# Sums by partition: the rows of seven arrays renumbered, six of them loaded and added whole

## The chip, the core and the metric

The kernel runs on one core of one Trainium2 chip. The metric is the device time of one execution in microseconds, the median of several runs. In the rows, PE is TensorE, DVE is VectorE, ACT is ScalarE, POOL is GpSimd and SP is SyncE, which here issues most of the transfers.

## The reference

A vision tower of depth one: 32 images of 96x96 are cut into 36 patches each, embedded to 256 numbers, given a class token, and passed through one attention and one mixture of experts. The part that matters here is the end:

```python
h = h + _L0_attn_ref(_layernorm(h), ...)          # 32 x 37 tokens of 256
h = h + _L0_ffn_ref(_layernorm(h), ...)

# in _L0_ffn_ref, per token
routed = jnp.einsum('te,teh->th', cw, eo)         # 6 chosen experts of 32, weighted
shared = silu(x @ shared_w_gate) * (x @ shared_w_up) @ shared_w_down
anchor = jnp.einsum('tl,tlh->th', acw, ao)        # 1 anchor expert of 16
out = routed + shared + ANCHOR_ALPHA * anchor
```

So every token receives seven rows of 256 numbers from the experts (six routed, one anchor), and these seven are added to `h`, which by then holds the residual and the shared expert.

## The kernel before, in words

The 1184 tokens stand as `NT` = 11 tiles of up to `TT` = 111 tokens, one token to a partition. `h` is an array in SBUF of 128 partitions by 11 tiles by 256 numbers.

The front of the kernel (embedding, attention, routing, shared expert) works block by block through these tiles. Then the tokens are sorted by expert: GpSimd scatters their rows into the array `rows_d` in HBM (L459), and SyncE fetches `XT` = 112 tiles of 128 sorted rows from it, one after the other (`load_rows`, L414). For each, TensorE transposes the rows (L814), multiplies up (L825) and down (L840), with ScalarE and VectorE between.

The results go to HBM again. `sums_d` is an array of rows of 256 numbers. It holds seven arrays of sums, one for each choice that a token has (`CHOICES` = 7). GpSimd scatters every finished tile of results there with an indirect transfer (`send`, L485), 66 of them, each row to the row number that VectorE and GpSimd worked out for it (`token_row`, `to_rows`, `choice_rows`). In the kernel before, choice c has a stretch of `CHOICE_ROWS` = 1240 rows of its own, and in it partition p has its 11 tiles' rows in sequence.

The end of the kernel brings the seven arrays back and adds them. `parts` (a view of the tile `W`) has 112 partitions by 7 arrays by 11 tiles by 256. `load_part(c)` (L416 to L421) loads choice c in the pieces of tiles that `PIECES` gives; array 0 of `parts` is the anchors', arrays 1 to 6 the six choices'. SyncE issues the anchors' load 16 tiles ahead of the last one, and the other six when the last scatter has landed (L430). VectorE waits for each piece and adds it to `h` (L1628), in the order of the arrays; after each array but the last, its next add waits for a semaphore, `dchain`, which the array's last add raises (`step`). Each add of the last array raises `fin_ok`, and on each of these SyncE issues the store of that piece of `h` (L436).

Two more transfers at the start fill rows of `sums_d` that no scatter writes (L387, L388).

What decides the order at the end is the order in which SyncE issues its transfers, and the order of the adds as they are written.

Of the kernel before, what the change touches and what calls it, by code (L numbers as in the profile page):

```python
# [33 lines left out]
TP = 112  # L34
TILES = [TT] * (IMAGES // 3) + [IMAGES % 3 * SEQ]
NT = len(TILES)
# [8 lines left out]
EXPERTS, GROUPS, TOPK = 32, 4, 6  # L45
# [3 lines left out]
CHOICES = TOPK + 1  # L49
# [14 lines left out]
TO_ROW = EXPERTS + 1  # L64
ROW = ALPHA_COL + 1 + TO_ROW
SUM_ROWS = NT * TP
CHOICE_ROWS = SUM_ROWS + 8
SPARE_ROW = CHOICES * CHOICE_ROWS

ROWS_PACKED = -(-TOKENS * TOPK // P)  # L70
LAST_FILLED = TOKENS * TOPK % P
# [23 lines left out]
def sums_before(i):  # L95
    return sum(summed(k) for k in range(i))
# [16 lines left out]
EARLY_COLS = 19482  # L113
TRI4 = 3 * LISTS
SMALL = TRI4 + 23
PIECES = [[(0, 4), (4, 8), (8, NT)]] * (CHOICES - 1) + [[(0, 4), (4, 7), (7, 9), (9, 10), (10, NT)]]
assert KINDS.count("F") == FULL and KINDS.count("M") == MIXED and KINDS.count("X") == EXTRAS
assert all(KINDS[:i].count("X") >= min(EXTRAS, INDEX[i] + 1) for i in range(XT) if KINDS[i] == "M")
assert FULL * D <= ANCHOR_COLS and XT <= P
# [4 lines left out]
def build(nc, pt, wt, posr, brow, wqkv, wo, wg1, wg2, lnwb, gwt, gbias, sgu, sd, wx,  # L124
          ident_c, cmask_c, turn_c, parity_c, cs_c, before_c, small_c, out):
    with ExitStack() as ctx:
        def sb(name, shape, dt=F32):
            return ctx.enter_context(nc.sbuf_tensor(name, shape, dt))

        def sem(name):  # L130
            return ctx.enter_context(nc.semaphore(name))
# [88 lines left out]
        token_row = sb("token_row", [P, 2, NT], I32)  # L220
# [25 lines left out]
        base = sb("base", [P, LISTS])  # L246
# [31 lines left out]
        parts = W[0:TP, 0:CHOICES * NT * D].rearrange("p (c t d) -> p c t d", c=CHOICES, t=NT)  # L278
# [3 lines left out]
        rows_d = nc.dram_tensor("rows_d", [DUMMY_ROW + 2 * P, ROW], F32).ap()  # L282
        sums_d = nc.dram_tensor("sums_d", [SPARE_ROW + P, D], F32).ap()

# [26 lines left out]
        meta_ok, acc_ok, ring_ok, ids_ok, spared = sem("meta_ok"), sem("acc_ok"), sem("ring_ok"), sem("ids_ok"), sem("spared")  # L311
        sent_anchor, sent_full, sent_mixed = sem("sent_anchor"), sem("sent_full"), sem("sent_mixed")
        fin_ld = [[sem(f"fin_ld{c}_{q}") for q in range(len(PIECES[c]))] for c in range(CHOICES)]
        fin_ok, out_st = sem("fin_ok"), sem("out_st")
# [34 lines left out]
        def _(sp):  # L349
# [31 lines left out]

            for half in range(2):
                sp.dma_start(rows_d[DUMMY_ROW + half * P:DUMMY_ROW + (half + 1) * P, :], padrow[:, :]).then_inc(ini_d, 16)
            of_choice = sums_d[0:SPARE_ROW, :].rearrange("(c r) d -> r c d", r=CHOICE_ROWS)[1:SUM_ROWS + 1, :, :]
            of_choice = of_choice.rearrange("(p t) c d -> p c t d", t=NT)
            n = TILES[-1]
            sp.dma_start(of_choice[n:TP, :, NT - 1, :], padrow[n:TP, 0:D].unsqueeze(1).to_broadcast([TP - n, CHOICES, D])).then_inc(ini_d, 16)  # L387
            sp.dma_start(of_choice[TT:TP, :, 0:NT - 1, :].rearrange("p c t d -> p c (t d)"),  # L388
# [6 lines left out]
            for p in range(LATE_PIECES):  # L395
                width = -(-(late[2] - late[1]) // LATE_PIECES)
                lo = late[1] + p * width
                hi = min(lo + width, late[2])
# [16 lines left out]

            def load_part(c):  # L416

                by_partition = sums_d[c * CHOICE_ROWS + 1:c * CHOICE_ROWS + 1 + SUM_ROWS, :].rearrange("(p t) n -> p t n", t=NT)
                k = c + 1 if c < TOPK else 0
                for q, (lo, hi) in enumerate(PIECES[k]):  # L420
                    sp.dma_start(parts[:, k, lo:hi, :], by_partition[:, lo:hi, :]).then_inc(fin_ld[k][q], 16)  # L421

            for i in range(XT):
                load_rows(i)
# [6 lines left out]
            for c in range(TOPK):  # L431
                load_part(c)
            out_v = out.rearrange("(p t) n -> p t n", t=NT)
            for q, (lo, hi) in enumerate(PIECES[-1]):
                sp.wait_ge(fin_ok, q + 1)
                sp.dma_start(out_v[:, lo:hi, :], h[0:TP, lo:hi, :]).then_inc(out_st, 16)  # L436
            sp.wait_ge(out_st, 16 * len(PIECES[-1]))

        @block.gpsimd
        def _(pool):  # L440
            pool.memset(ones[:, :], 1.0).then_inc(ini, 1)
            pool.memset(padrow[:, :], 0.0).then_inc(ini, 1)
            pool.memset(xrow[:, :, ALPHA_COL:ALPHA_COL + 1], ANCHOR_ALPHA)
            pool.iota(token_row[:, 0, :], pattern=[[1, NT]], base=1 - CHOICE_ROWS, channel_multiplier=NT)
            pool.iota(token_row[:, 1, :], pattern=[[1, NT]], base=1 + TOPK * CHOICE_ROWS, channel_multiplier=NT).then_inc(ids_ok, 1)
            pool.wait_ge(ids_ok, 1)
            pool.tensor_copy(to_rows[:, :], token_row[:, 0, :]).then_inc(ini, 1)
            pool.tensor_copy(xrow[:, :, ROW - 1], token_row[:, 1, :]).then_inc(ini, 1)
            pool.memset(h[:, :, :], 0.0).then_inc(ini, 1)
            pool.memset(v_pad[:, :, :, :], 0.0).then_inc(ini, 1)  # L450
            pool.memset(ring[:, :], 0.0).then_inc(ring_ok, 1)
            pool.wait_ge(ini, 6)
            pool.wait_ge(empty, 32)

            def scatter(t, choices, done):

                n = TILES[t]
                for j in choices:
                    pool.indirect_dma_start(rows_d, bass.IndirectOffsetOnAxis(ap=slot[0:n, t, j:j + 1], axis=0),  # L459
                                            xrow[0:n, t, :], None).then_inc(done, 16)  # L460

            for b, tiles in enumerate(BLOCKS[:-2]):
                pool.wait_ge(slot_ok, b + 1)
                for t in tiles:
                    scatter(t, [0], scat_anchor)
                for t in tiles:
                    scatter(t, range(1, CHOICES), scat)
            pool.wait_ge(slot_ok, NB - 1)
            for t in BLOCKS[-2]:
                scatter(t, [0], scat_anchor)  # L470
            scatter(NT - 3, [1], scat)
            pool.wait_ge(slot_ok, NB)
            scatter(NT - 1, [0], scat_anchor)
            for t in range(NT - 3, NT):
                scatter(t, range(2 if t == NT - 3 else 1, CHOICES), scat)

            pool.wait_ge(hs_ok, NB)
            pool.memset(spent[:, 0:until_scattered], 0.0).then_inc(mixed_zero, 1)
            pool.wait_ge(scat_anchor, 16 * NT)
            pool.wait_ge(scat, 16 * NT * TOPK)  # L480
            pool.wait_ge(ini_d, 16 * 4)
            pool.memset(spent[:, until_scattered:MIXED * RING], 0.0).then_inc(mixed_zero, 1)

            def send(rows, src, done):
                pool.indirect_dma_start(sums_d, bass.IndirectOffsetOnAxis(ap=rows, axis=0), src, None).then_inc(done, 16)  # L485

            for t in range(ANCHOR_PACKED):
                pool.wait_ge(acc_ok, min(t + ANCHORS, ANCHOR_TILES))
                if t == ANCHOR_PACKED - 1:
                    pool.wait_ge(spared, 1)  # L490
                send(ring_rows[:, t * RING + D:(t + 1) * RING], ring[:, t * RING:t * RING + D], sent_anchor)
            for i in range(FIRST_ROUTED, XT):
                k = INDEX[i]
                if KINDS[i] == "F":
                    pool.wait_ge(Y_ok, k + 1)
                    send(tok_full[:, k:k + 1], Y[:, k, :], sent_full)
                if KINDS[i] == "M":
                    pool.wait_ge(acc_ok, sums_before(i) + 1)
                    if k == MIXED - 1:
                        pool.wait_ge(spared, 2)  # L500
                    send(mixed_rows[:, k * RING + D:(k + 1) * RING], mixed[:, k * RING:k * RING + D], sent_mixed)

        @block.tensor
        def _(pe):
# [136 lines left out]
            def second_transposes(b):  # L641
                pe.wait_ge(x2_ok, BLOCKS[b][-1] + 1)
                if b:
                    pe.wait_ge(slot_ok, b)
                for t in BLOCKS[b]:
                    (_, at), n = within(b, t), TILES[t]
                    for k in range(KC):
                        m = pe.transpose(B[1][:, k * BT + at:k * BT + at + n], xrow[0:n, t, k * P:(k + 1) * P], ident[0:n, 0:n])
                m.then_inc(x2T_ps, 1)
# [368 lines left out]
        def _(dve):  # L1018
# [146 lines left out]
            def choice_rows(b):  # L1165
                t0, k, n = BLOCKS[b][0], len(BLOCKS[b]), TT
                to = xrow[0:n, t0:t0 + k, ALPHA_COL + 1:ALPHA_COL + TO_ROW]
                dve.scalar_tensor_tensor(to, to, float(CHOICE_ROWS),
                                         to_rows[0:n, t0:t0 + k].unsqueeze(2).to_broadcast([n, k, EXPERTS]), ALU.mult, ALU.add)

            def choose(b):
# [16 lines left out]
            def choose_and_attend(b, c):  # L1188
# [24 lines left out]
                until(here)  # L1213
                here = guarded_sums(b)
                choice_rows(b)
                until(other)
                other = root_better(0, 1)
# [407 lines left out]
            for c in range(CHOICES):  # L1625
                for q, (lo, hi) in enumerate(PIECES[c]):
                    dve.wait_ge(fin_ld[c][q], 16)
# [43 lines left out]
def constants():  # L1671
# [24 lines left out]
    small[:, TRI4 + 21] = last  # L1696
    small[:, TRI4 + 20] = SPARE_ROW + row
    small[:, TRI4 + 22] = [ANCHOR_COLS if i < XT and KINDS[i] != "A" else 0 for i in row]
# [19 lines left out]
```

## Time and profile before

| | us |
|---|---|
| median of 3 runs | 429.94 |
| lowest, highest | 425.55, 434.78 |
| the profiled execution's own time | 429.65 |
| its span in the trace | 427.8 |

The profiled execution lies 0.29 us below the median, and 1.85 us of it lie outside the span. Times in the rows count from the span's start. TensorE is busy for 351.2 us of the span (82%), VectorE for 278.5 us (65%).

### The profile page before, as it was taken

The numbers are of one execution on the slowest core, as the hardware profiler recorded it, in microseconds if no ns is written. First come the engines' busy times: TensorE is split into PE (matmuls) and PEld (weight loads), VectorE is DVE, ScalarE is ACT, GpSimd is POOL, SyncE is SP. The second block draws the span as 40 slices with busy tenths as digits, with TensorE's granted clock in tenths as the row PEclk, the third lists the DMA queues.
The fourth block names the chain that finished last, engine by engine and source line by source line (L and its number), as shares of the span: only waits on it lengthen the run. The fifth ranks groups of instructions, "written<-read, shape, count | busy, mean of one in ns | idle before, by whom it ended". The sixth has DMA issues, their size and how long they took to land.

```text
span 427.8 us, 8817 instructions
## 1 busy us (share of the span) xinstructions
PE 351.2 (82%) x2552; PEld 304.0 (71%) x2552; DVE 278.5 (65%) x1171; ACT 188.6 (44%) x471; POOL 182.8 (43%) x159
## 2 busy tenths in 40 slices
PE   5899999989899869872989899999999999992000
PEld 3686978778697756761767689999999999991000
DVE  0365789979798774788357675555466665664675
ACT  1143153532435223310157557777877777770000
POOL 6000000588878758668862344443423344342000
PEclk9899999999999895986889989999999999997555
DMA  8899999986497533695654545555555559523998
GB/s 231 278 332 334 326 323 322 428 287 125 116 377 183 109 70 83 171 391 152 149 161 124 170 143 169 165 175 160 159 158 155 163 159 287 166 89 109 265 266 235
DMA packets 55823, 88.44 MB, mean 207 GB/s; under 512 B 16145, under 2 KB 46521, under 8 KB 55513
## 3 DMA queue, kind: packets, MB, share of 16 engines
q1 hardware_dynamic: 38192, 67.66, 51.3%
q0 software_dynamic: 16720, 19.48, 17.0%
q10 hardware_dynamic: 864, 0.73, 0.6%
q8 instruction: 21, 0.34, 0.3%
q14 instruction: 26, 0.21, 0.2%
HBM read 50.62 MB, written 37.09 MB: 205 GB/s over the span
## 4 chain that ended last, share of the span: by engine, by line
PE 61%; DVE 19%; DMA 7%; issue 4%; ACT 3%; SPq 3%; DVEq 2%; another core or an unknown queue 1%; POOLq 0%; ACTq 0%
PE B L825 20%; PE B L840 12%; PE B L814 5%; DMA W<-sums_d 5%; PE B L516 5%; PE B L551 3%; PE B L634 2%; PE B L620 2%; PE B L600 2%; DMA W<-in_wg 2%; PE B L705 2%; DVEq L319 2%; SPq L421 2%; PE B L658 1%; DVE stats L1037 1%
## 5 line engine op out<-in xcount | busy, mean ns | idle before, releaser
L459 POOL DMA_INDIRECT rows_d<-spent,slot x77 | 105.0, 1364 | 104.5 <-issue 92.7
L825 PEld LDWEIGHTS B<-e_sb,UPW 128*128 128x128 f32 x796 | 106.0, 194 | 11.1 <-issue 4.6
L825 PE MATMUL B<-e_sb,UPW 128*128 128x128 f32 x796 | 109.4, 278 | 1.5 <-ACT UPW L983 0.7
L840 PE MATMUL B<-W,e_sb 128*128 x224 | 70.4, 397 | 3.7 <-DVE e_sb L1599 3.5
L1599 DVE TENSOR_TENSOR e_sb<-e_sb,B 128x128 f32<-128x128 f32 (+1 forms) x112 | 32.3, 288 | 62.1 <-ACT e_sb L992 37.0
L983 ACT COPY UPW<-W 128x512 f32 (+1 forms) x112 | 63.9, 570 | 18.1 <-issue 10.0
L485 POOL DMA_INDIRECT sums_d<-spent x32 | 31.2, 976 | 48.6 <-DVE spent L1591 45.1
L992 ACT ACTIVATE e_sb<-B 128x128 f32<-128x128 f32 (+1 forms) x112 | 30.8, 275 | 34.3 <-PE B L825 27.8
L814 PE MATMUL B<-ident,e_sb 128*128 128x128 f32 x224 | 43.5, 277 | 0.3 <-DMA e_sb<-rows_d 0.3
L840 PEld LDWEIGHTS B<-W,e_sb 128*128 128x128 f32 x224 | 34.4, 194 | 7.4 <-issue 5.6
L516 PE MATMUL B<-W 128*111 128x256 f32 (+1 forms) x132 | 34.9, 413 | 4.7 <-DMA W<-in_pt 4.6
L485 POOL DMA_INDIRECT sums_d<-W,tok_full x24 | 23.2, 967 | 30.4 <-ACT W L997 27.6
L987 ACT COPY e_sb<-B 128x256 f32<-128x256 f32 x88 | 32.2, 366 | 2.2 <-PE B L814 2.1
L1591 DVE SCALAR_TENSOR_TENSOR spent<-B,wcol,spent 128x256 f32<-128x256 f32 (+1 forms) x63 | 30.4, 482 | 4.1 <-PE B L840 3.0
L516 PEld LDWEIGHTS B<-W 128*111 128x111 f32 (+1 forms) x132 | 23.8, 188 | 12.7 <-DMA W<-in_pt 5.6
L1628 DVE TENSOR_TENSOR h<-h,W 112x1024 f32<-112x1024 f32 (+3 forms) x23 | 23.6, 1049 | 11.3 <-DMA W<-sums_d 10.9
L814 PEld LDWEIGHTS B<-ident,e_sb 128*128 128x128 f32 x224 | 28.5, 144 | 0.8 <-DMA e_sb<-rows_d 0.7
L1291 DVE TENSOR_TENSOR e_sb<-B,spent 111x444 f32<-111x444 f32 (+1 forms) x44 | 23.6, 597 | 4.1 <-PE B L600 4.1
L1568 DVE TENSOR_TENSOR wcol<-e_sb,turn 128x1 f32<-128x1 f32 x112 | 17.1, 152 | 5.2 <-PE B L814 5.0
L600 PE MATMUL B<-W 32*111 32x222 f32 (+1 forms) x176 | 15.5, 369 | 4.6 <-ACT W L911 4.6
L608 PE MATMUL B<-spent 128*128 128x256 f32 x70 | 18.8, 418 | 0.0
L485 POOL DMA_INDIRECT sums_d<-ring x10 | 9.7, 971 | 20.9 <-DVE ring L1591 18.4
(250 smaller groups left out, 539.4 us busy)
## 6 DMA issues: line engine op xcount, KB each, us to landing
e_sb<-rows_d SPq DMA_DIRECT2D x112, 161.0 KB
rows_d<-spent SPq DMA_DIRECT2D x2, 7728.0 KB, 44.8
W<-in_wx SPq DMA_DIRECT2D x1, 6643.0 KB
W<-sums_d SPq DMA_DIRECT2D x13, 448.0 KB, 12.2
W<-in_wx SPq DMA_DIRECT2D x10, 516.5 KB
W<-in_wx SPq DMA_DIRECT2D x1, 4576.0 KB
W<-in_pt SPq DMA_DIRECT2D x4, 666.0 KB, 7.3
W<-sums_d SPq DMA_DIRECT2D x7, 336.0 KB, 13.1
```

Source lines behind the costliest of these rows:

```text
L459: pool.indirect_dma_start(rows_d, bass.IndirectOffsetOnAxis(ap=slot[0:n, t, j:j + 1], axis=0), xrow[0:n, t, :], None).then_inc(done, 16)
L485: pool.indirect_dma_start(sums_d, bass.IndirectOffsetOnAxis(ap=rows, axis=0), src, None).then_inc(done, 16)
L516: m = pe.matmul(B[0][0:TILES[t], i * D:(i + 1) * D], patch_view(b)[:, c, at:at + TILES[t]], w_patch[:, c, :], start=c == 0, stop=c == PC - 1)
L600: m = pe.matmul(B[4 + r][0:n, 2 * k * n:2 * (k + 1) * n], qk[strip, KC + k, at:at + n], q_two[strip, :, k, at:at + n], start=True, stop=True)
L814: m = pe.transpose(B[i % 2][:, k * P:(k + 1) * P], G[:, i % GB, k * P:(k + 1) * P], ident[:, :])
L825: mm = pe.matmul(B[2 + i % 2][:, m * P:(m + 1) * P], UPW[:, i % 2, at:at + P], GT[:, i % 2, k, :], start=k == 0, stop=k == KC - 1)
L840: pe.matmul(B[6 + i % 2][:, 0:D], hid[:, i % 2, :], weights, start=True, stop=True).then_inc(D_ps, 1)
L983: act.copy(UPW[:, i % 2, 0:n], W[:, bass.ds(e, size)][:, 0:n]).then_inc(upw_ok, 1)
L987: act.copy(GT[:, i % 2, :, :].rearrange("p k s -> p (k s)"), B[i % 2][:, 0:D]).then_inc(gt_by[True], 1)
L992: act.activation(S[0:n, i % 2, :], B[2 + i % 2][0:n, 0:P], ACT.Silu).then_inc(silu_ok, 1)
L1591: dve.scalar_tensor_tensor(sums, B[6 + i % 2][:, 0:D], wcol[:, i:i + 1], sums, ALU.mult, ALU.add).then_inc(acc_ok, 1)
L1599: dve.tensor_tensor(out[0:n, i % 2, :], S[0:n, i % 2, :], ups, ALU.mult).then_inc(H_ok, 1)
```

## The change

The rows of `sums_d` are numbered partition by partition: partition p has a stretch of `OWN_ROWS` = 77 rows, in it each choice 11 rows, one for each tile. The row of partition p, choice c, tile t is 1 + 77 p + 11 c + t, where it was 1 + 1240 c + 11 p + t. The 11 rows of one choice and one partition lie in sequence either way (11,264 bytes). The numbers that the row numbers are made from change; the instructions that make them do not.

`PIECES` makes one piece of each array but the last. The last one (choice 5, array 6) keeps its five pieces.

```diff
 SUM_ROWS = NT * TP
-CHOICE_ROWS = SUM_ROWS + 8
-SPARE_ROW = CHOICES * CHOICE_ROWS
+OWN_ROWS = CHOICES * NT
+SPARE_ROW = TP * OWN_ROWS + 8
...
-PIECES = [[(0, 4), (4, 8), (8, NT)]] * (CHOICES - 1) + [[(0, 4), (4, 7), (7, 9), (9, 10), (10, NT)]]
+PIECES = [[(0, NT)]] * (CHOICES - 1) + [[(0, 4), (4, 7), (7, 9), (9, 10), (10, NT)]]
...
-            of_choice = sums_d[0:SPARE_ROW, :].rearrange("(c r) d -> r c d", r=CHOICE_ROWS)[1:SUM_ROWS + 1, :, :]
-            of_choice = of_choice.rearrange("(p t) c d -> p c t d", t=NT)
+            of_choice = sums_d[1:1 + TP * OWN_ROWS, :].rearrange("(p c t) d -> p c t d", c=CHOICES, t=NT)
...
-                by_partition = sums_d[c * CHOICE_ROWS + 1:c * CHOICE_ROWS + 1 + SUM_ROWS, :].rearrange("(p t) n -> p t n", t=NT)
                 k = c + 1 if c < TOPK else 0
                 for q, (lo, hi) in enumerate(PIECES[k]):
-                    sp.dma_start(parts[:, k, lo:hi, :], by_partition[:, lo:hi, :]).then_inc(fin_ld[k][q], 16)
+                    sp.dma_start(parts[:, k, lo:hi, :], of_choice[:, c, lo:hi, :]).then_inc(fin_ld[k][q], 16)
...
-            pool.iota(token_row[:, 0, :], pattern=[[1, NT]], base=1 - CHOICE_ROWS, channel_multiplier=NT)
+            pool.iota(token_row[:, 0, :], pattern=[[1, NT]], base=1 - NT, channel_multiplier=OWN_ROWS)
...
-                dve.scalar_tensor_tensor(to, to, float(CHOICE_ROWS),
+                dve.scalar_tensor_tensor(to, to, float(NT),
```

SyncE's queue at the end of the program, before: from the last piece of array 4 on to the first store (`W` is where `parts` lies, a size is partitions by numbers).

```order
L421 DMA W<-sums_d 112x768
L421 DMA W<-sums_d 112x1024 x2
L421 DMA W<-sums_d 112x768
L421 DMA W<-sums_d 112x1024
L421 DMA W<-sums_d 112x768
L421 DMA W<-sums_d 112x512
L421 DMA W<-sums_d 112x256 x2
L436 DMA out_h<-h 112x1024 [waits fin_ok]
```

The same queue now, from the first load after the last scatter on to the first store.

```order
L419 DMA W<-sums_d 112x2816 [waits sent_mixed,D_ps]
L419 DMA W<-sums_d 112x2816 x4
L419 DMA W<-sums_d 112x1024
L419 DMA W<-sums_d 112x768
L419 DMA W<-sums_d 112x512
L419 DMA W<-sums_d 112x256 x2
L434 DMA out_h<-h 112x1024 [waits fin_ok]
```

Behind the last scatter there are ten loads where there were twenty, and each of arrays 1 to 5 is one of them.

VectorE at the end of the program, before: the adds of arrays 4 (second and third pieces), 5 and 6; `fin_ld5_2` is the landing of array 5's piece 2.

```order
L1628 TENSOR_TENSOR h<-h,W 112x1024 [waits fin_ld4_1]
L1628 TENSOR_TENSOR h<-h,W 112x768 [waits fin_ld4_2]
L1628 TENSOR_TENSOR h<-h,W 112x1024 [waits fin_ld5_0,dchain]
L1628 TENSOR_TENSOR h<-h,W 112x1024 [waits fin_ld5_1]
L1628 TENSOR_TENSOR h<-h,W 112x768 [waits fin_ld5_2]
L1628 TENSOR_TENSOR h<-h,W 112x1024 [waits fin_ld6_0,dchain]
L1628 TENSOR_TENSOR h<-h,W 112x768 [waits fin_ld6_1]
L1628 TENSOR_TENSOR h<-h,W 112x512 [waits fin_ld6_2]
L1628 TENSOR_TENSOR h<-h,W 112x256 [waits fin_ld6_3]
L1628 TENSOR_TENSOR h<-h,W 112x256 [waits fin_ld6_4]
```

The same stretch now.

```order
L1626 TENSOR_TENSOR h<-h,W 112x2816 [waits fin_ld4_0,dchain]
L1626 TENSOR_TENSOR h<-h,W 112x2816 [waits fin_ld5_0,dchain]
L1626 TENSOR_TENSOR h<-h,W 112x1024 [waits fin_ld6_0,dchain]
L1626 TENSOR_TENSOR h<-h,W 112x768 [waits fin_ld6_1]
L1626 TENSOR_TENSOR h<-h,W 112x512 [waits fin_ld6_2]
L1626 TENSOR_TENSOR h<-h,W 112x256 [waits fin_ld6_3]
L1626 TENSOR_TENSOR h<-h,W 112x256 [waits fin_ld6_4]
```

An add of arrays 0 to 5 covers all 2816 numbers of a partition and waits for the landing of the whole array. The five adds of array 6 stand as before. TensorE and ScalarE have the same rows as before, GpSimd too, but for the length of `sums_d`.

## Rows read from the trace of the kernel before

**Rows 1.** The page's chain that ended last, shares by line.

```profile
PE 61%; DVE 19%; DMA 7%; issue 4%; ACT 3%; SPq 3%; DVEq 2%; another core or an unknown queue 1%; POOLq 0%; ACTq 0%
```

**Rows 2.** The same chain in order of time, from 386 us (start, us, what).

```profile
387.41 0.71 PE B L840 x2
...
389.70 2.67 DMA sums_d<-spent
...
392.43 0.34 SPq L421
...
399.70 20.66 DMA W<-sums_d
...
420.45 2.69 DVE h L1628 x3
```

**Rows 3.** Timeline, 385 to 429 us (start, length, engine, line; idle before it and releaser).

```profile
388.86 3.22 DVE L1628 TENSOR_TENSOR h<-h,W 112x1024 f32<-112x1024 f32 x3
...
392.43 14.12 SPq L421 DMA_DIRECT2D W<-sums_d  x20
396.88 1.23 DVE L1628 TENSOR_TENSOR h<-h,W 112x1024 f32<-112x1024 f32 x1 [4.80 <-DMA W<-sums_d]
398.43 2.32 DVE L1628 TENSOR_TENSOR h<-h,W 112x1024 f32<-112x1024 f32 x2 [0.32 <-DMA W<-sums_d]
401.68 1.23 DVE L1628 TENSOR_TENSOR h<-h,W 112x1024 f32<-112x1024 f32 x1 [0.93 <-DMA W<-sums_d]
...
415.89 1.23 DVE L1628 TENSOR_TENSOR h<-h,W 112x1024 f32<-112x1024 f32 x1 [0.91 <-DMA W<-sums_d]
417.46 2.22 DVE L1628 TENSOR_TENSOR h<-h,W 112x1024 f32<-112x1024 f32 x2 [0.34 <-DMA W<-sums_d]
420.45 3.37 DVE L1628 TENSOR_TENSOR h<-h,W 112x1024 f32<-112x1024 f32 x5 [0.77 <-DMA W<-sums_d]
421.70 3.65 SPq L436 DMA_DIRECT2D out_h<-h  x5
```

**Rows 4.** VectorE's timeline from 419 us: the last add of array 5.

```profile
418.72 0.96 DVE L1628 TENSOR_TENSOR h<-h,W 112x768 f32<-112x768 f32 x1
```

**Rows 5.** VectorE's groups by shape, 388 to 428 us (busy us, mean ns, idle before).

```profile
L1628 DVE TENSOR_TENSOR h<-h,W 112x1024 f32<-112x1024 f32 x13 | 15.8, 1224 | 10.9 <-DMA W<-sums_d 10.9
L1628 DVE TENSOR_TENSOR h<-h,W 112x768 f32<-112x768 f32 x7 | 6.7, 956 | 0.4
L1628 DVE TENSOR_TENSOR h<-h,W 112x256 f32<-112x256 f32 x2 | 0.8, 419 | 0.0
```

**Rows 6.** Busy time by stretch (stretch; us; each engine; PEclk, DMA share, GB/s).

```profile
182.00:192.00 10.00, 7.74 (x31) 6.28 (x30) 8.95 (x57) 1.13 (x3) 6.28 (x5) 0.83 1.03 393
350.00:360.00 10.00, 10.00 (x79) 9.64 (x78) 6.13 (x28) 7.32 (x20) 3.88 (x4) 1.00 0.80 230
...
394.00:396.00 2.00, 0.00 (x0) 0.00 (x0) 0.00 (x0) 0.00 (x0) 0.00 (x0) 0.50 0.99 307
...
396.00:420.00 24.00, 0.00 (x0) 0.00 (x0) 17.04 (x15) 0.00 (x0) 0.00 (x0) 0.50 1.03 267
```

**Rows 7.** Transfers issued, 391 to 428 us (KB each, median us to landing).

```profile
W<-sums_d SPq DMA_DIRECT2D x11, 448.0 KB, 12.2
W<-sums_d SPq DMA_DIRECT2D x6, 336.0 KB, 14.6
```

**Rows 8.** Transfers issued, 180 to 193 us.

```profile
W<-in_wx SPq DMA_DIRECT2D x4, 516.5 KB
```

**Rows 9.** SyncE's timeline, 352 to 356 us, the anchors' load between tiles' loads.

```profile
352.73 0.33 SPq L414 DMA_DIRECT2D e_sb<-rows_d  x1
353.17 1.33 SPq L421 DMA_DIRECT2D W<-sums_d  x3
355.04 1.27 SPq L414 DMA_DIRECT2D e_sb<-rows_d  x2
```

More of the change, by code:

```diff
@@ L443, in _ @@
             pool.memset(xrow[:, :, ALPHA_COL:ALPHA_COL + 1], ANCHOR_ALPHA)
-            pool.iota(token_row[:, 0, :], pattern=[[1, NT]], base=1 - CHOICE_ROWS, channel_multiplier=NT)
-            pool.iota(token_row[:, 1, :], pattern=[[1, NT]], base=1 + TOPK * CHOICE_ROWS, channel_multiplier=NT).then_inc(ids_ok, 1)
+            pool.iota(token_row[:, 0, :], pattern=[[1, NT]], base=1 - NT, channel_multiplier=OWN_ROWS)
+            pool.iota(token_row[:, 1, :], pattern=[[1, NT]], base=1 + TOPK * NT, channel_multiplier=OWN_ROWS).then_inc(ids_ok, 1)
             pool.wait_ge(ids_ok, 1)
```

## The prediction

> **What bounds the kernel now.** The chain that ended last comes first. It is TensorE's for 61% of the span [rows 1], and nothing of that is touched: the change acts on the end alone, so the second view is the same chain in order of time from 386 us [rows 2]. TensorE's last product starts at 387.41, the last scatter into `sums_d` is issued at 389.70 and takes 2.67 us to land, SyncE's first load follows at 392.43, and from 399.70 on the chain is one long wait on a load, 20.66 us, until VectorE's adds of the last array. So the end is bound by bringing six arrays back, not by adding them. The third view, the timeline of that stretch [rows 3], shows how the two engage: VectorE adds a piece, sits idle for 0.3 to 0.9 us until the next piece lands, adds again. Array 1's first add starts at 396.88, array 2's at 401.68: an array every 4.7 us or so (401.68 to 420.45 is four arrays, 4.69 us each). The fourth view gives the transfers' pace: from 396 to 420 us they move 267 GB/s with a DMA share of 1.03, so the queues have no gap that a transfer could be saved from [rows 6]. One array is 112 x 11 KB = 1.26 MB, and 1.26 MB at 267 GB/s is 4.72 us, the period that the adds show. An array's three adds take 2 x 1.224 + 0.956 = 3.40 us [rows 5], less than the 4.7 us in which the next one lands.
>
> **What the change removes.** Ten of the twenty loads behind the last scatter, two of the three anchors' loads, and twelve of 23 adds. SyncE spends 14.12 us on issuing twenty loads, 392.43 to 406.55 [rows 3], while the pieces take 12.2 to 14.6 us in the median from issue to landing [rows 7]: the issues run far ahead of the data, so ten fewer are worth nothing. They cost nothing either, since the first issue stands where it stood.
>
> An add of 2816 numbers is priced by the slope of the shapes in the trace: from 256 to 1024 numbers it rises from 419 to 1224 ns, 1.05 ns a number [rows 5], so 1224 + 1792 x 1.05 = 3.10 us, 0.30 us less than three pieces. For arrays 0 to 4 this lies under the wait for the next array (3.10 against 4.72 us), and is worth nothing. Array 0 is added from 388.86 on, long before array 1 lands, so that it is also covered.
>
> **What the change adds.** Array 5 is the last that is loaded whole, and its add can't begin before its last byte has landed. Now its pieces are added while the rest of it still lands: the third piece starts at 418.72 [rows 4], right when the add ahead of it is done (417.46 + 1.22) and about when it has landed (the second piece landed at about 417.4, and 336 KB at 267 GB/s are 1.29 us more, 418.7). After the change the whole add of 3.10 us starts at that point, 418.7, and ends at 421.8. Array 6's first add, which waits for it, starts at 421.84 instead of 420.45 [rows 3]: **+1.4 us**. By then array 6's pieces have landed, or land as fast as they are added; in the trace the five adds run back to back too, 3.37 us. The stores follow these adds: the first is issued at 421.70, when the first add is done, and the span ends 6.1 us later, so that the whole delay reaches the end. Had the cover been wider (an array's period of 4.72 us over an add of 3.10) it would not help: this add lies behind the last byte of its array, and only 1.72 us of transfer (448 KB at 267 GB/s) for array 6's first piece lie beside it.
>
> **The pace of the transfers.** This is the disputed term, since no row of before shows a load of 11 KB to a partition from this array. With rows of 3 and 4 KB, five arrays of 6.31 MB take 23.6 us at 267 GB/s. The nearest rows on either side: the first two microseconds of the same loads run at 307 GB/s, which for five arrays would be 20.6 us, 3.0 us less; the stretch from 350 to 360, where loads and scatters of several kinds mix, runs at 230, which would be 27.4 us, 3.8 us more [rows 6]. I take no change of pace: the nearest row is that of the very same loads, the bytes, the 112 partitions and the number of engines are the same, and a DMA share of 1.03 says that the engines are moving data all the time rather than starting transfers. The rows of the weights' loads say the same from the other side: pieces of 516.5 KB [rows 8], 4.1 KB to a partition and 128 partitions, move at 393 GB/s beside scatters [rows 6]. So short rows alone do not hold the pace down to 267.
>
> A rule of the Trainium skill speaks here for the change: DMA: Bandwidth & Descriptors, in Rules for kernel authors, asks for 128 partitions and at least 1 MiB per DMA where bandwidth is wanted. The change gives it the second half (1.26 MB in place of 0.46) and not the first. The 393 GB/s of 0.53 MB pieces are a measurement against that second half, where transfers are queued one behind another.
>
> **What only moves.** The scatters are as many, with other addresses; each puts the same rows of 1 KB into HBM. The one that matters is the last, 2.67 us [rows 2]; I take it as it is, with 0.3 us either way. SyncE's anchors' load in the middle takes 1.33 us for three issues [rows 9]; one takes a third. TensorE is busy for 10.00 of 10.00 us around it [rows 6], with tiles loaded six ahead, so the 0.9 us are worth nothing. Should one load of 1.26 MB hold up the next tiles' loads in the queue, it does so as three loads of together the same size do now.
>
> **The sum**, against the profiled execution's own 429.65 us: 429.65 + 1.4 = 431.05, so **431.0 us**. The median of the runs lies 0.3 us above that execution, which is within what the runs differ.
>
> **Rivals.** First, the pace does rise with the longer rows, to the 393 GB/s of the weights' loads. Then an array lands every 3.21 us, and the adds (3.10 us and some 0.04 for the semaphore) are nearly the bound. The add of array 1's first piece starts at 396.88 [rows 3]; its other 0.80 MB take 2.04 us more at that pace, so that array 1 has landed at 398.9 and array 5, four periods later, at 411.8. Its add ends at 414.9, and array 6's first add starts there instead of at 420.45: -5.5 us, 424.1 us. For it: the first two microseconds at 307 show that these loads can go faster. Against it: the weights' rows, which are no longer than before. A part of the way, 307 GB/s, gives -3.0 + 1.4, 428.0 us.
>
> Second, and on the slower side, the pace falls with the new distances. One place decides: where the loads read from. Two partitions' rows of one choice lie 11 KB apart now, and 77 KB after. Were the pace the 230 GB/s of the mixed stretch, the five arrays would take 3.8 us more, and with the 1.4 us the time would be 434.9 us. It decides between no change and slower by 2% (438.5 us) at about 211 GB/s, where six arrays of 7.57 MB take 35.8 us in place of 28.4. Against it: the weights are read at distances of 128 KB from one partition to the next (a row of `W_COLS` = 32,768 numbers) at 393 GB/s. [...]
>
> Third, the change doesn't do what it says: a load of 112x2816 could be moved in shorter rows after all. The order of instructions shows one transfer for each array and one add, and even in rows of 1 KB it would be the pace that suffers, as in the second rival.
>
> **How the numbers follow.** The forecast (same pace, the whole add exposed) has 0.73, the faster pace in whole or in part 0.14, the slower pace 0.11, the third 0.02. The range starts from the bounds of the pace, 428.0 and 434.9 us. The runs before differ by -1.0% to +1.1% of their median, and the faster pace reaches down to 424.1, so I widen it to 425.5 to 436.0. About 2% is what a measurement of this kernel can tell from no change; 421.3 and 438.5 us are these bounds. No rival reaches the lower one; with the spread of the runs I give it 0.03. Slower by over 2% needs a pace under 211 GB/s, 0.04. The rest, 0.93, is no change.
>
> **What would show it.** In the profile after, VectorE's adds of 112x2816 should take 3.1 us each and stand 4.7 us apart, with some 1.6 us of idle time ahead of each; the last of them should start at about 418.7 and array 6's first add 3.1 us later with no wait for a load, then five adds back to back, and the span should end 6.1 us after the first store's issue, at about 429. The stretch from 396 to 418 should show 267 GB/s. The prediction is wrong if the arrays land at another period than 4.7 us, or if array 6's first add still waits for its load.

## The result, and the profile after

| | before | changed |
|---|---|---|
| median of 42 runs each, us | 429.73 | 431.42 |
| ratio, 95% interval | | 1.006, 1.0035 to 1.0086 |
| span of the profiled execution, us | 427.8 | 428.7 |

The changed kernel is a little slower: no change by the 2% bound, but clear of zero. This ratio and those below compare fast runs alone, those within 1.5% of the fastest of their kernel, so that it is not the quotient of the two medians. The end of the chain that ended last, in order of time, answers to [rows 2].

```profile
387.63 0.71 PE B L838 x2
...
389.92 4.54 DMA sums_d<-spent
...
394.52 0.33 SPq L419
...
396.40 21.88 DMA W<-sums_d
...
418.38 3.10 DVE h L1626
...
421.50 1.23 DVE h L1626
...
423.60 1.27 DVE h L1626 x3
```

Three things differ. The last scatter, issued at 389.92, holds the chain for 4.54 us where it held it for 2.67. The wait on the loads ends at 418.38, earlier than the 420.45 of before although the loads started later. And behind it stands a whole add, 3.10 us, before array 6's adds. The timeline of the same stretch shows where each comes from.

```profile
389.08 3.08 DVE L1626 TENSOR_TENSOR h<-h,W 112x2816 f32<-112x2816 f32 x1
389.92 3.09 POOL L483 DMA_INDIRECT sums_d<-spent  x1 [0.79 <-DVE spent L1602]
394.52 4.73 SPq L419 DMA_DIRECT2D W<-sums_d  x10
401.27 3.09 DVE L1626 TENSOR_TENSOR h<-h,W 112x2816 f32<-112x2816 f32 x1 [9.11 <-DMA W<-sums_d]
405.64 3.09 DVE L1626 TENSOR_TENSOR h<-h,W 112x2816 f32<-112x2816 f32 x1 [1.28 <-DMA W<-sums_d]
...
418.38 6.49 DVE L1626 TENSOR_TENSOR h<-h,W 112x2816 f32<-112x2816 f32 x6 [1.13 <-DMA W<-sums_d]
422.76 3.71 SPq L434 DMA_DIRECT2D out_h<-h  x5
```

GpSimd's issue of the last scatter took 3.09 us, with VectorE's add of array 0 running from 389.08 to 392.16 across it. In the kernel before it took 1.22 us:

```profile
387.94 0.97 POOL L485 DMA_INDIRECT sums_d<-spent  x1 [1.70 <-DVE spent L1591]
389.70 1.22 POOL L485 DMA_INDIRECT sums_d<-spent  x1 [0.79 <-DVE spent L1604]
```

There the first add of array 0 ended at 388.86 + 1.23 = 390.09 and the issue at 390.92; now the add ends at 392.16 and the issue at 393.01. Both times the issue ends 0.83 to 0.85 us behind the end of the add that was running when it began; the scatter ahead, with no long add beside it, took 0.97.

The pace of the loads, to be held against [rows 6]:

```profile
396.00:418.00 22.00, 0.00 (x0) 0.00 (x0) 12.37 (x4) 0.00 (x0) 0.00 (x0) 0.50 0.99 292
```

292 GB/s instead of 267, an array every 4.28 us (401.27 to 418.38 is four) instead of 4.69. From TensorE's last product on, the account of the two profiles is:

| stretch, us | before | changed | difference |
|---|---|---|---|
| last product to the first load's issue | 5.02 | 6.89 | +1.87 |
| first load's issue to the add of array 5's last or only piece | 26.29 | 23.86 | -2.43 |
| from there to array 6's first add | 1.73 | 3.12 | +1.39 |
| from there to the end | 7.35 | 7.20 | -0.15 |
| sum | 40.39 | 41.07 | +0.68 |

The product itself starts 0.22 us later, which makes the 0.9 us between the spans. Runs of one kernel differ by 2% and more; over the profiles below that product starts anywhere from 384.7 to 392.0 us (one case apart). So the experiments are compared by the stretch from the product to the end, and by their ratio to the kernel before where they were timed. Each diff is against the changed kernel.

### The profile page after: what moved, and what is told of

It reads as the page before. It is cut to its first block, busy times and chain, and to the rows that moved or that the text cites. A ratio compares the mean times of both kernels' runs of the same rounds, so it can differ in the third digit from the quotient of the medians.

```text
span 428.7 us, 8793 instructions
## 1 busy us (share of the span) xinstructions
PE 348.9 (81%) x2552; PEld 303.0 (71%) x2552; DVE 277.2 (65%) x1159; ACT 189.2 (44%) x471; POOL 186.0 (43%) x159
## 4 chain that ended last, share of the span: by engine, by line
PE 61%; DVE 19%; DMA 8%; issue 4%; ACT 3%; DVEq 2%; SPq 1%; POOLq 0%
PE B L823 20%; PE B L838 12%; PE B L812 5%; DMA W<-sums_d 5%; PE B L514 4%; PE B L549 3%; PE B L632 2%; DMA W<-in_wg 2%; PE B L618 2%; DVEq L319 2%; PE B L598 2%; PE B L703 2%; PE B L656 1%; DVE h L1626 1%; DMA sums_d<-spent 1%
## 5 line engine op out<-in xcount | busy, mean ns | idle before, releaser
L457 POOL DMA_INDIRECT rows_d<-spent,slot x77 | 106.1, 1378 | 102.4 <-issue 93.3
L483 POOL DMA_INDIRECT sums_d<-spent x32 | 33.2, 1038 | 48.5 <-DVE spent L1589 46.6
L514 PE MATMUL B<-W 128*111 128x256 f32 (+1 forms) x132 | 33.4, 398 | 5.6 <-DMA W<-in_pt 5.4
L514 PEld LDWEIGHTS B<-W 128*111 128x111 f32 (+1 forms) x132 | 22.6, 179 | 13.2 <-DMA W<-in_pt 6.7
L1626 DVE TENSOR_TENSOR h<-h,W 112x2816 f32<-112x2816 f32 (+4 forms) x11 | 21.9, 2022 | 13.9 <-DMA W<-sums_d 13.8
L1289 DVE TENSOR_TENSOR e_sb<-B,spent 111x444 f32<-111x444 f32 (+1 forms) x44 | 23.6, 597 | 4.1 <-PE B L598 4.1
```

Of the source, the lines that this page charges most:

```text
L514: m = pe.matmul(B[0][0:TILES[t], i * D:(i + 1) * D], patch_view(b)[:, c, at:at + TILES[t]], w_patch[:, c, :], start=c == 0, stop=c == PC - 1)
L1626: m = dve.tensor_tensor(h[0:TP, lo:hi, :], h[0:TP, lo:hi, :], parts[:, c, lo:hi, :], ALU.add)
```

## The experiments

The theory: VectorE's add of array 0 holds up the last scatter's issue; the pace rose because rows are longer, or because they lie further apart; the whole add of array 5 lies bare. The rival on the first point: the new addresses slow the last scatter.

**1. The anchors' array in three pieces again.**

```diff
-PIECES = [[(0, NT)]] * (CHOICES - 1) + [...]
+PIECES = [[(0, 4), (4, 8), (8, NT)]] + [[(0, NT)]] * (CHOICES - 2) + [...]
```

> The changed kernel with the anchors' array (array 0) loaded and added in three pieces again. If GpSimd's last scatter is held up until the add that VectorE has begun ends (the theory), its issue takes about 1.2 us instead of 3.09 and SyncE's first load behind it starts 1.9 us earlier, near 392.6; the end comes 1.9 us earlier, span about 426.8. If the new row numbers make the last scatter slow (the rival), its issue still takes about 3.1 us and the span stays at 428.7.

```profile
391.74 3.22 DVE L1626 TENSOR_TENSOR h<-h,W 112x1024 f32<-112x1024 f32 x3
392.58 1.22 POOL L483 DMA_INDIRECT sums_d<-spent  x1 [0.79 <-DVE spent L1602]
395.31 4.71 SPq L419 DMA_DIRECT2D W<-sums_d  x10
```

The timeline has the issue at 1.22 us with the new addresses. TensorE's last product began at 390.29 here, so the first load follows it by 5.02 us, as before. The rival of the addresses is out. The stretch is 39.81 us (41.07 in the changed kernel), with an array every 4.35 us; the ratio is 0.999 (0.995 to 1.003). Of the 1.9 us that were forecast for the end 1.26 arrived: counted from the product the first load did come 1.87 us earlier, but from it to array 5's add it took 24.33 us instead of 23.86. The span, 430.1, did not come out as forecast, because the product was late.

**2. Only the anchors' array whole.**

```diff
-PIECES = [[(0, NT)]] * (CHOICES - 1) + [...]
+PIECES = [[(0, NT)]] + [[(0, 4), (4, 8), (8, NT)]] * (CHOICES - 2) + [...]
```

> Rows by partition, only the anchors' array loaded and added whole, arrays 1 to 5 in three pieces. By the theory (the add of array 0 holds up the last scatter) the issue takes 3.09 us as in the changed kernel and the first load starts 1.9 us later than in the kernel before, with nothing gained behind it: the slowest version, about 429.7 us of span. By the rival that the whole arrays 1 to 5 are the cause, the issue takes 1.2 us and the span is that of the kernel before, 427.8.

```profile
387.94 3.08 DVE L1626 TENSOR_TENSOR h<-h,W 112x2816 f32<-112x2816 f32 x1
388.78 3.09 POOL L483 DMA_INDIRECT sums_d<-spent  x1 [0.79 <-DVE spent L1602]
393.38 13.24 SPq L419 DMA_DIRECT2D W<-sums_d  x20
```

The issue takes 3.09 us again, and the first load comes 6.89 us behind the product (386.49), as in the changed kernel. That one whole add does it. What I had wrong is that nothing would be gained behind it: with the loads in pieces of 3 and 4 KB an array lands every 4.31 us, so the stretch is 40.21 us; ratio 0.999 (0.993 to 1.005). From 396 to 416 us these loads move 292 GB/s, as in the changed kernel: the long rows are not what raised the pace.

**3. The numbering alone**, all pieces as before, timed, and profiled twice.

```diff
-PIECES = [[(0, NT)]] * (CHOICES - 1) + [...]
+PIECES = [[(0, 4), (4, 8), (8, NT)]] * (CHOICES - 1) + [...]
```

> Rows by partition, all arrays in the pieces of the kernel before: the renumbering alone. If the pace rose from 267 to 292 GB/s because of rows of 11 KB, this run shows 267 again, an array every 4.7 us, the last scatter's issue at 1.2 us and a span of 427.8, as before. If the distance of 77 KB between partitions is what raised the pace, it shows an array every 4.3 us and a span about 2 us shorter than before. If the new numbers slow the last scatter, its issue takes 3.1 us.

> Rows by partition, in the pieces of the kernel before, profiled again. It had an array every 4.52 us, and the kernel with the same loads behind a later start had 4.31; the kernel before had 4.69 and 4.71. If the numbering by partition alone raises the pace, this stays under 4.6; if it is chance, it may show 4.7.

An array every 4.52 us in the first profile (282 GB/s), every 4.34 in the second (288 GB/s); the issue 1.22 us both times. The stretch is 39.11 and 38.30 us, 1.3 to 2.3 us shorter than before, and 2.0 to 2.8 us shorter than in the changed kernel: at the end, the renumbering gains and the whole arrays lose. The ratio to the kernel before, 0.9997 (0.995 to 1.005), has too wide an interval to show a gain of this size. The second profile's stretch of windows:

```profile
397.00:417.00 20.00, 0.00 (x0) 0.00 (x0) 14.52 (x13) 0.00 (x0) 0.00 (x0) 0.50 1.03 288
```

**4. Whole arrays, by choice**, a partition's rows 12 KB apart, also profiled twice. `PIECES` stays as in the changed kernel.

```diff
-OWN_ROWS = CHOICES * NT
-SPARE_ROW = TP * OWN_ROWS + 8
+STEP = NT + 1
+CHOICE_ROWS = STEP * TP + 8
+SPARE_ROW = CHOICES * CHOICE_ROWS
...
```

> Rows by choice as in the kernel before, but with a partition's rows 12 KB apart instead of 11, so that a whole array still goes as 112 rows of 11 KB; arrays 0 to 5 loaded and added whole. If the length of the rows raised the pace, it shows an array every 4.3 us, 292 GB/s, and a span of 428.7 like the changed kernel. If the distance of 77 KB did, it shows an array every 4.7 us and a span of about 430.8.

> Rows by choice, 12 KB apart, whole arrays, profiled again. It had an array every 4.49 us. If whole rows alone raise the pace, it stays between 4.4 and 4.6, under the 4.7 of the kernel before and over the 4.3 of the changed kernel; if it is chance, it may show 4.3 or 4.7.

An array every 4.49 us, then every 4.88. The issue takes 3.09 us in both, with the old order of the arrays: once more the add and not the address. The stretch is 43.04 and 44.86 us, and the ratio 1.013 (1.006 to 1.020): whole arrays without the new numbering are slower than the kernel before; whether by less than 2% the interval leaves open. The window of the second profile:

```profile
396.00:416.00 20.00, 0.00 (x0) 0.00 (x0) 10.40 (x4) 0.00 (x0) 0.00 (x0) 0.50 1.01 264
```

**5. The kernel before, once more.**

> The kernel before, unchanged, profiled once more: how far the pace of its loads repeats. So far an array lands every 4.69 us in the kernel before, every 4.52 and 4.31 in the two runs with rows by partition in pieces, every 4.28 and 4.35 in those with whole arrays, every 4.49 with whole arrays by choice. If the layout sets the pace, this shows 4.7 again. If the pace differs from run to run by itself, it may show anything from 4.3 to 4.7, and then nothing of the difference between before and after may be put down to the change.

An array every 4.71 us, 268 GB/s from 394 to 416 us, the stretch 40.55 us. So the kernel before repeats its pace; the two pairs of experiments 3 and 4 do so less well. Taking all profiles of 112 partitions: by choice 4.69, 4.71, 4.49, 4.88 us an array; by partition 4.28 to 4.52 in seven profiles (those of 1 to 3, the changed kernel, 6 and 7). Within the latter, pieces have 4.31, 4.52 and 4.34, whole arrays 4.28, 4.35, 4.36 and 4.49: the row's length shows nothing. One run by choice (4.49) reaches into the other group. Counted from the first load's issue the groups do not touch. With the arrays in pieces, array 6's first add starts 28.02 and 28.05 us behind it by choice, and 25.86 to 26.67 by partition; with whole arrays, array 5's add starts 25.68 and 27.58 us behind it by choice, and 23.86 to 24.33 by partition. So the difference is the numbering's, some 0.3 us an array, and its size is known only roughly. Which part of the numbering makes it, the 77 KB between partitions or something that changes along with them, is not shown.

**6. VectorE waits for the last scatters before it adds array 0.**

```diff
+            dve.wait_ge(sent_mixed, 16 * MIXED)
             for c in range(CHOICES):
```

> The changed kernel, but VectorE waits for the landing of the last scatters before it adds array 0. If the add of array 0 is what holds up the last scatter's issue, the issue now takes 0.97 us like all others, with no add beside it (it took 1.22 with a short add, 3.09 with a long one), the first load starts 2.1 us earlier counted from TensorE's last product (4.8 us after it instead of 6.9), and the stretch from that product to the end falls from 41.1 to about 39.0 us. If something else makes that issue long, it stays at 3.1 and 41.

```profile
392.38 0.97 POOL L483 DMA_INDIRECT sums_d<-spent  x1 [0.79 <-DVE spent L1602]
394.82 3.09 DVE L1627 TENSOR_TENSOR h<-h,W 112x2816 f32<-112x2816 f32 x1 [3.20 <-DMA sums_d<-spent]
394.86 4.71 SPq L419 DMA_DIRECT2D W<-sums_d  x10
```

0.97 us with no add beside it, and the first load 4.77 us behind the product (390.09), as forecast; the stretch is 39.41 us, where 39.0 were forecast. The ratio, 1.001 (0.997 to 1.005), does not resolve it.

**7. The same, with array 5 in pieces.**

```diff
-PIECES = [[(0, NT)]] * (CHOICES - 1) + [...]
+PIECES = [[(0, NT)]] * (CHOICES - 2) + [[(0, 4), (4, 8), (8, NT)]] + [...]
```

> The same, and array 5 in its three pieces again, so that only arrays 0 to 4 are whole. If the whole add of array 5 lies bare at the end (the +1.4 us of the prediction), the wait of array 6's first add goes back to a load, and the stretch from TensorE's last product to the end falls by 1.4 us more, to about 37.6 us. If the last load would have been waited for anyway, it stays at 39.0.

```profile
410.93 3.10 DVE h L1627
414.06 3.24 DVE h L1627 x3
417.32 2.69 DVE h L1627 x3
```

The stretch is 38.95 us: half a microsecond less, not 1.4. The chain shows why: array 4's whole add now starts at 410.93, and array 5's three adds and array 6's five stand behind it without a wait for a load. The bare add has moved one array ahead. From array 4's add to the end it took 13.77 us, and 14.64 in experiment 6, so that the pieces of array 5 gave 0.87 us; the loads up to that add took 0.40 us longer here (20.40 us from the first issue against 20.00). The ratio is 0.996 (0.993 to 0.9996).

**8. Arrays of 128 partitions.**

```diff
-TP = 112
+TP = 128
```

> The changed kernel with arrays of 128 partitions instead of 112 (16 partitions more of zeros, that are loaded, added and stored too: 14% more bytes in these transfers; the transfer that fills them at the start grows from 1 to 17 partitions). If 112 partitions are what holds the pace at 267 to 295 GB/s, it rises to about 390 as in the weights' loads of 128 partitions: an array of 1.44 MB every 3.7 us instead of 4.28, and the stretch from TensorE's last product to the end falls by some 3 us to 38. If reading these rows from HBM holds it, the pace stays at 295 GB/s, an array every 4.9 us, and the stretch grows to about 44 us.

```profile
432.00:448.00 16.00, 0.00 (x0) 0.00 (x0) 10.98 (x4) 0.00 (x0) 0.00 (x0) 0.50 1.00 422
```

From 432 to 448 us, the pace rises to 422 GB/s: an array of 1.44 MB every 3.38 us, and the stretch falls to 36.12 us although 14% more bytes move. But the kernel is slower, 1.078 (1.073 to 1.082), because TensorE's last product comes at 423.38 us. The table of waits shows where the front lost it:

```profile
POOL rows_d L457 <- issue: 146.4, 76, 73.6
...
PE B L812 <- DMA e_sb<-rows_d: 36.5, 2, 36.2
```

GpSimd's scatters of token rows stood still for 146.4 us in total (93.3 in the changed kernel), and TensorE waited 36.2 us for its first tiles. Most of the difference is one stop in GpSimd's timeline, where the changed kernel has 0.30 us between two scatters:

```profile
165.03 1.36 POOL L457 DMA_INDIRECT rows_d<-spent,slot  x1 [40.71 <-issue]
```

The filling transfer had grown from 1 partition to 17.

**9. 128 partitions put right**, whole arrays and pieces. The 16 added partitions are filled by a transfer of their own, VectorE waits as in 6; arrays 0 to 4 are whole and 5 in pieces, or all in pieces.

```diff
-TP = 112
+TP = 128
-            sp.dma_start(of_choice[TT:TP, ...
+            for lo, hi in ((TT, 112), (112, TP)):
+                sp.dma_start(of_choice[lo:hi, ...
```

> Arrays of 128 partitions, with the zeros of the 16 added partitions written by a transfer of their own; VectorE waits for the last scatters before array 0's add; arrays 0 to 4 whole, 5 in three pieces, 6 in five. If the late start of the run with 128 partitions came from the filling transfer of 17 partitions alone, TensorE's last product starts at 385 to 390 us again. Then the parts add up: first load 4.8 us behind that product, array 1 about 5.9 us after its issue, an array every 3.4 us, so that array 6's first add starts at 25.4 us and the stretch from the product to the end is about 32 us instead of 40.4 before: some 8 us less, 421.6 us, a ratio of 0.98. If the 128 partitions delay the front in another way, the product stays late and the gain is lost.

> The same, but arrays 0 to 5 in the three pieces of the kernel before. If the number of partitions sets the pace and the length of a row does not, an array again lands every 3.4 us, and VectorE, whose three adds of an array take 3.40 us, is as long as the loads: the stretch is about 0 to 1 us longer than with whole arrays. If rows of 11 KB are needed for the pace, an array lands every 4 us or more, and the stretch is some 2.5 us longer.

The product is back at 387.83 and 391.95 us. With whole arrays the stretch is 33.77 us and the ratio 0.993 (0.989 to 0.997), with pieces 32.95 us and 0.993 (0.989 to 0.997). VectorE's timeline of the whole arrays, and then of the pieces:

```profile
398.30 3.09 DVE L1628 TENSOR_TENSOR h<-h,W 128x2816 f32<-128x2816 f32 x1 [2.64 <-DMA W<-sums_d]
401.69 3.09 DVE L1628 TENSOR_TENSOR h<-h,W 128x2816 f32<-128x2816 f32 x1 [0.30 <-DMA W<-sums_d]
...
408.46 9.76 DVE L1628 TENSOR_TENSOR h<-h,W 128x2816 f32<-128x2816 f32 x9 [0.30 <-DMA W<-sums_d]
```

```profile
400.49 3.31 DVE L1628 TENSOR_TENSOR h<-h,W 128x1024 f32<-128x1024 f32 x3 [0.57 <-DMA W<-sums_d]
404.01 3.30 DVE L1628 TENSOR_TENSOR h<-h,W 128x1024 f32<-128x1024 f32 x3 [0.22 <-DMA W<-sums_d]
...
418.18 3.37 DVE L1628 TENSOR_TENSOR h<-h,W 128x1024 f32<-128x1024 f32 x5 [0.24 <-DMA W<-sums_d]
```

For the whole arrays 32 us and a ratio of 0.98 were forecast. Array 6's first add came 27.02 us behind the product instead of 25.4: array 4's whole add (408.46) and array 5's three follow one another without a wait for a load, as in experiment 7. Now VectorE and the loads are about equal, 0.2 to 0.3 us of idle time an array. I had expected whole arrays to be ahead by their shorter adds (3.09 against some 3.3 us an array). They are not: their first add can begin 5.69 us after the first load's issue (392.61), that of the pieces 3.77 us after it (396.72), and this is not won back. Both beat the kernel before with an interval clear of 1, and by way of it the changed one. The gain in time, 0.7%, is less than the 6.6 to 7.4 us by which the stretch is shorter (1.5 to 1.7%). GpSimd's timeline shows a trace of the added filling in the front, one stop in each profile, first the whole arrays, then the pieces:

```profile
133.74 1.40 POOL L458 DMA_INDIRECT rows_d<-spent,slot  x1 [12.45 <-issue]
```

```profile
138.44 1.36 POOL L458 DMA_INDIRECT rows_d<-spent,slot  x1 [17.46 <-issue]
```

No profile of 112 partitions has such a stop. Whether it reaches the end is open: TensorE's first tile starts at 210.13 and 217.04 us in these two, at 209.07 to 215.03 with 112 partitions.

## Why the prediction came out as it did

The forecast, 431.0 us and no change, was borne out by the time: 430.58 us in the profiled execution, 431.42 in the median. Two of its steps were wrong in opposite directions, the pace by -2.43 us and the last scatter by +1.87. That they nearly cancel is luck. By the prediction's own sign, "if the arrays land at another period than 4.7 us", its account of the loads failed: they landed every 4.28 us.

**The exposed add: right.** 3.10 us were forecast for an add of 2816 numbers, 3.09 are in the profile; +1.4 us for the delay of array 6's first add, +1.39 measured, with no wait for a load between them. That the ten fewer issues and the shorter adds of the other arrays are worth nothing held too: each of these adds ends 1.1 to 1.3 us before the next array lands. Experiment 7 qualifies the step: taking away the whole add of array 5 gave 0.87 us back behind array 4's add, not 1.4, since array 4's whole add then lay bare.

**The pace: wrong.** "I take no change of pace" was the disputed term. It rose from 267 to 292 GB/s, and the stretch that holds the loads became 2.43 us shorter. The pace makes 2.0 us of that (6.31 MB take 23.6 us at 267 GB/s and 21.6 at 292); the other 0.4 us are not taken apart here. The bounds of the sum contained it (-3.0 to +3.8 us), the value taken did not. The second rival had named the place, with its sign turned round: the numbering does matter, but rows of partitions 77 KB apart came faster than 11 or 12 KB apart, not slower. (Its 2% bound counts six arrays where its other figure counts five; by five it would lie at some 203 GB/s, not 211.) The first rival had the sign right and its reason, longer rows, wrong. That the length of rows is not what counts was right in the prediction, by the weights' row [rows 6] and by experiments 2 and 3. And the 393 GB/s of the weights, which have 128 partitions, pointed to what holds the pace down most: with 128 partitions these loads moved 422 GB/s (experiment 8).

**The last scatter: wrong.** "I take it as it is, with 0.3 us either way." It cost 1.87 us more, since array 0's add, which the prediction put down as covered because array 1 lands long after, runs beside GpSimd's last issue and holds it up (experiments 1, 2, 4 and 6). The cover for VectorE's time was there; what the add holds besides its own time was not asked. The row of before shows it already: 1.22 us for that issue against 0.97 for the others.

**What the account leaves open.** The two profiles differ by 0.9 us, the 42 runs of each by 1.5 to 3.7 us. The changed kernel's profile has the highest pace of all runs with its layout (4.28 us an array; others 4.31 to 4.52), and four periods at 4.4 would add half a microsecond. The rest is not accounted for by any row here.

## What to carry to other kernels

Before an instruction on VectorE is made longer because its engine waits anyway, look at what GpSimd issues beside it, and for how long. Where each load is followed by its consumer, pieces can pay for their overhead at both ends of the chain: the first add starts earlier and the last one lies less bare (32.95 us in pieces against 33.77 in experiment 9). And if loads move much less than others in the same kernel, compare their number of partitions first (422 GB/s against 292 here), then the length of rows and the size of transfers.

## What the runs showed of the hardware

- **VectorE's adds and GpSimd's scatters.** The issue of one indirect transfer took 0.97 us with no add across it, 1.22 us beside an add of 1024 numbers and 3.09 us beside one of 2816, in every profile of the kind: five with a whole array 0 (3.09), five with pieces (1.22), four with VectorE held back (0.97). The Trainium skill, SBUF — State Buffer, in SBUF: two separate sides, states that a VectorE instruction with two inputs in SBUF and a GpSimd operation that reads SBUF exclude each other on the port pair that they share, and that the later one waits until the first is done. The adds here have both inputs in SBUF, and the trace agrees, with the issue's end 0.83 to 0.85 us behind the add's. The Trainium skill tells on the same page, in Who interferes with whom, of a probe in which a `tensor_tensor` did not stall a DMA; the adds here are `tensor_tensor`, and this indirect transfer was held up, 3.09 us against 0.97. That it is held because GpSimd reads the row numbers from SBUF is an argument and not shown.
- **112 and 128 partitions.** Loads to 112 partitions moved 264 to 292 GB/s, in rows of 3 to 11 KB; to 128 partitions 409 to 422. By the rule of the Trainium skill (DMA: Bandwidth & Descriptors, Why a DMA increments its semaphore by 16 and not by 1), 112 partitions come to 16 engines with seven each. The Trainium skill also has ports of SBUF that serve groups of four partitions (SBUF — State Buffer, Door 1), so that seven in sequence would cross them. The runs show the number of partitions to matter; that the ports are the reason is not shown.
- **A filling transfer of 17 partitions.** 1.2 MB of zeros to 17 partitions early in the kernel went with a stop of 40.71 us in GpSimd's scatters and a wait of 36.2 us for TensorE's first tiles. Divided into 1 and 16 partitions, the same bytes went with stops of 12.45 and 17.46 us in the scatters and with no wait of TensorE for a tile over 1.7 us. By the rule of the Trainium skill (DMA: Bandwidth & Descriptors, Why a DMA increments its semaphore by 16 and not by 1), a leading size of 17 comes to one engine of sixteen; no run here shows the engines.
